# Deeper rings in the routed-expert loop of a fused attention and mixture-of-experts block

### Which function is being tuned?

```python
xn = layernorm(x)                                   # 4096 rows of 128
x  = x + attn(xn) + ffn(xn)
# ffn: a router picks the 2 best of 16 experts for each row
a  = silu(xn @ w1[e] + b1[e]) * (xn @ w3[e] + b3[e])    # 176 wide, two experts a row
y  = sum over the 2 experts of weight * (a @ w2[e] + b2[e])
z  = silu(xn @ sw1 + sb1) * (xn @ sw3 + sb3) @ sw2 + sb2   # shared expert, all rows
# attn: per-position, per-head diagonal scores, softmax over the 16 sequences, times a sum of values
```

### What was edited?

The loop runs four steps past its last up product instead of two: the activation turn belongs to step p-2, the down product to p-4. The ring of `ra` gets three pairs of places; the banks of turned activations and of down products become two each. The rows of step p+2 are turned into columns 352 to 480 of the banks that the up products of step p use, right behind them, and the two share one semaphore. ScalarE copies them out ahead of its Silu. Five of the last dispatch scatters get waits on the last shared-expert products and the first two up products of the loop. The loop's additions move two steps later.

```diff
-X_BANK, AT_BANK, DN_BANK = (2, 5, 5, 5, 5, 6), 7, 4
+X_COL, AT_BANK, DN_BANK = F2, (5, 7), (6, 4)
-ADD_AT = tuple(range(64, 84))
+ADD_AT = tuple(range(68, 88))
-PACE_Z = {11: 1, 16: 2, 24: 3, 33: 4, 41: 5, 48: 6}
-PACE_T = {12: 1, 19: 2, 26: 3, 35: 4, 43: 5, 50: 6}
+PACE_Z = {11: 1, 16: 2, 24: 3, 33: 4, 41: 5, 48: 6, 58: 7, 60: 8}
+PACE_T = {12: 1, 19: 2, 26: 3, 35: 4, 43: 5, 50: 6, 61: 7}
+PACE_R = {59: 1, 62: 2}
...
-            for p in range(-1, NP + 2):
+            for p in range(NP + 4):
...
         def x_bank(p):
-            return PS[:, X_BANK[p if p < 4 else 4 + p % 2], 0:width(p) * P]
+            if p < 2:
+                return PS[:, AT_BANK[p], 0:2 * P].rearrange("p (b e) -> p b e", e=P)
+            return PS[:, UP_BANK[p % 2]:UP_BANK[p % 2] + width(p), X_COL:X_COL + P]
...
+                            if n in PACE_R:
+                                pool.wait_ge(r_up, PACE_R[n])
                             pool.indirect_dma_start(xslot, ...)
...  # VectorE
                 if has(p):
                     dve.wait_ge(r_sg, p + 1)
-                    dve.tensor_tensor(ra[:, q:q + w, :], sg[:, q:q + w, :], ups(p, F, F2), ALU.mult).then_inc(r_a, 1)
+                    dve.tensor_tensor(ra[:, k:k + w, :], sg[:, q:q + w, :], ups(p, F, F2), ALU.mult).then_inc(r_a, 1)
                 if has(p + 2):
                     low(p + 2)
-                if has(p - 2):
-                    w, v = width(p - 2), 2 * (p - 2) % UN
-                    dve.wait_ge(r_dn, p - 1)
+                if has(p - 4):
+                    w, v = width(p - 4), 2 * (p - 4) % UN
+                    dve.wait_ge(r_dn, p - 3)
                     dve.tensor_tensor(yb[:, v:v + w, :], ...)
...  # ScalarE
                     act.wait_ge(r_up, p + 1)
+                    if has(p + 2):
+                        upper(p + 2)
                     act.activation(sg[:, q:q + w, :], ups(p, 0, F), ACT.Silu).then_inc(r_sg, 1)
-                if has(p + 2):
-                    upper(p + 2)
-                if has(p - 1):
+                if has(p - 2):
...  # TensorE, after the up products of step p
-                    ins.then_inc(r_up, 1)
+                    if has(p + 2):
+                        ins = turn_rows(p + 2)
+                    ins.then_inc(r_up, 1)
-                if has(p + 2):
-                    turn_rows(p + 2)
-                if has(p - 1):
-                    (wait r_a, r_att; turn the activations of p - 1)
-                if has(p - 2):
-                    (wait r_y; down products of p - 2)
+                if has(p - 4):
+                    b = p % 2
+                    pe.wait_ge(r_att, p - 3)
+                    if p > 5:
+                        pe.wait_ge(r_y, p - 5)
+                    (down products of p - 4, into DN_BANK[b])
+                if has(p - 2):
+                    pe.wait_ge(r_a, p - 1)
+                    (turn the activations of p - 2, into AT_BANK[p % 2])
```

More of the change, by code:

```diff
@@ L209, in build @@
         sg = prod_w[:, 2 * P:2 * P + 4 * F].rearrange("p (b w) -> p b w", b=4)
-        ra = sS[:, 0].rearrange("p c w -> p (c w)")[:, 0:4 * F].rearrange("p (b w) -> p b w", b=4)
+        ra = sS[:, 0].rearrange("p c w -> p (c w)")[:, 0:6 * F].rearrange("p (b w) -> p b w", b=6)
         yb = fw[:, UN * ROW:UN * (ROW + P)].rearrange("p (u e) -> p u e", e=P)
@@ L797, in low @@
                 q, w = 2 * (p % 2), width(p)
-                dve.wait_ge(r_xh, p + 1)
-                dve.tensor_tensor(rxl[:, q:q + w, :].rearrange("p b e -> p (b e)"), x_bank(p),
-                                  rxh[:, q:q + w, :].rearrange("p b e -> p (b e)").bitcast(F32), ALU.subtract).then_inc(r_xl, 1)
+                dve.tensor_tensor(rxl[:, q:q + w, :], x_bank(p), rxh[:, q:q + w, :].bitcast(F32), ALU.subtract).then_inc(r_xl, 1)
             def run(p):
                 if has(p):
-                    q, w = 2 * (p % 2), width(p)
+                    q, k, w = 2 * (p % 2), 2 * (p % 3), width(p)
                     dve.wait_ge(r_sg, p + 1)
-                    dve.tensor_tensor(ra[:, q:q + w, :], sg[:, q:q + w, :], ups(p, F, F2), ALU.mult).then_inc(r_a, 1)
+                    dve.tensor_tensor(ra[:, k:k + w, :], sg[:, q:q + w, :], ups(p, F, F2), ALU.mult).then_inc(r_a, 1)
                 if has(p + 2):
                     low(p + 2)
-                if has(p - 2):
-                    w, v = width(p - 2), 2 * (p - 2) % UN
-                    dve.wait_ge(r_dn, p - 1)
-                    dve.tensor_tensor(yb[:, v:v + w, :], PS[:, DN_BANK, 0:w * P].rearrange("p (b e) -> p b e", e=P),
+                if has(p - 4):
+                    w, v = width(p - 4), 2 * (p - 4) % UN
+                    dve.wait_ge(r_dn, p - 3)
+                    dve.tensor_tensor(yb[:, v:v + w, :], PS[:, DN_BANK[p % 2], 0:w * P].rearrange("p (b e) -> p b e", e=P),
                                       RX[:, v:v + w, CWT:CWT + 1].to_broadcast([P, w, P]), ALU.mult).then_inc(r_y, 1)
@@ L828, in add_rows @@
                 dve.tensor_tensor(o, rows, o, ALU.add).then_inc(s_l2 if k else s_l1, 1)
-            low(0)
-            for p in range(-1, NP + 2):
+            for p in range(2):
+                dve.wait_ge(r_xh, p + 1)
+                low(p)
+            for p in range(NP + 4):
                 if p == 0:
@@ L983, in upper @@
                 q, w = 2 * (p % 2), width(p)
-                act.wait_ge(r_tp, p + 1)
-                act.activation(rxh[:, q:q + w, :].rearrange("p b e -> p (b e)"), x_bank(p), ACT.Copy).then_inc(r_xh, 1)
+                return act.activation(rxh[:, q:q + w, :], x_bank(p), ACT.Copy)
             def run(p):
@@ L990, in run @@
                     act.wait_ge(r_up, p + 1)
+                    if has(p + 2):
+                        upper(p + 2)
                     act.activation(sg[:, q:q + w, :], ups(p, 0, F), ACT.Silu).then_inc(r_sg, 1)
-                if has(p + 2):
-                    upper(p + 2)
-                if has(p - 1):
-                    b, w = (p - 1) % 2, width(p - 1)
-                    act.wait_ge(r_at, p)
-                    if p == 1:
+                if has(p - 2):
+                    b, w = p % 2, width(p - 2)
+                    act.wait_ge(r_at, p - 1)
+                    if p == 2:
                         act.wait_ge(k_r1, 1)
-                    act.activation(raT[0:FH, b, 0:2 * w * P], PS[0:FH, AT_BANK, 0:2 * w * P], ACT.Copy).then_inc(r_att, 1)
-            upper(0)
+                    act.activation(raT[0:FH, b, 0:2 * w * P], PS[0:FH, AT_BANK[b], 0:2 * w * P], ACT.Copy).then_inc(r_att, 1)
+            for p in range(2):
+                act.wait_ge(r_tp, p + 1)
+                upper(p).then_inc(r_xh, 1)
             steps(run, {0: lambda: z_copy(6), 1: lambda: z_copy(7)})
@@ L1202, in turn_rows @@
             def turn_rows(p):
-                if 2 <= p <= 4:
-                    pe.wait_ge(r_xl, p)
                 v = 2 * p
@@ L1207, in turn_rows @@
                 for i in range(width(p)):
-                    j = v + i
-                    ins = pe.transpose(x_bank(p)[:, i * P:(i + 1) * P], RX[:, j % UN, 1:P + 1], ident)
-                ins.then_inc(r_tp, 1)
+                    ins = pe.transpose(x_bank(p)[:, i, :], RX[:, (v + i) % UN, 1:P + 1], ident)
+                return ins
             def run(p):
@@ L1225, in run @@
                                             start=(k == 0), stop=(k == 2))
-                    ins.then_inc(r_up, 1)
                     if has(p + 1) and p % 2:
                         read_experts(p + 1)
-                if has(p + 2):
-                    turn_rows(p + 2)
-                if has(p - 1):
[L1232 to L1238, removed]
-                        for k in range(2):
-                            ins = pe.transpose(PS[0:FH, AT_BANK, (2 * i + k) * P:(2 * i + k + 1) * P],
+                    if has(p + 2):
+                        ins = turn_rows(p + 2)
@@ new lines, in run @@
+                    ins.then_inc(r_up, 1)
+                if has(p - 4):
+                    b = p % 2
+                    pe.wait_ge(r_att, p - 3)
+                    if p == 4:
+                        pe.wait_ge(s_za, NG)
+                    if p > 5:
+                        pe.wait_ge(r_y, p - 5)
+                    for i in range(width(p - 4)):
+                        e = value.pop(2 * (p - 4) + i)
+                        for k in range(2):
+                            n = FH + 1 - k
+                            ins = pe.matmul(PS[:, DN_BANK[b], i * P:(i + 1) * P], raT[0:n, b, (2 * i + k) * P:(2 * i + k + 1) * P],
+                                            w2b[0:n, k * P:NE * F2][:, bass.ds(e, P)], start=(k == 0), stop=(k == 1))
+                    ins.then_inc(r_dn, 1)
@@ L1241, in run @@
+                if has(p - 2):
+                    q = 2 * ((p - 2) % 3)
+                    pe.wait_ge(r_a, p - 1)
+                    for i in range(width(p - 2)):
+                        for k in range(2):
```

(6 more changed lines are left out.)

### Where does the old version spend its time?

The page is one execution under the profiler, slowest core; times in us unless marked ns, Lnnn a source line. Parts: engine busy times, 40 slices in busy tenths (PEclk is TensorE's granted clock), DMA queues, the critical chain, the costliest instruction groups (busy, mean ns, idle before and its releaser), DMA issues.

```text
span 219.2 us, 4106 instructions
## 1 busy us (share of the span) xinstructions
PE 202.5 (92%) x1177; PEld 155.4 (71%) x1177; DVE 156.7 (71%) x422; ACT 102.5 (47%) x228; POOL 158.3 (72%) x169
## 2 busy tenths in 40 slices
PE   7989989999999995989999999999999999999830
PEld 6755565555465641434799999999999999999610
DVE  5999899749997965475387887878445555777760
ACT  2356898522533246344464445544455544455210
POOL 8316757777778777777777777777777777777773
PEclk9999996999999998899999999999999999999996
DMA  6999299911779956411123533333343366936687
GB/s 163 362 399 403 36 196 213 247 54 57 174 158 289 232 169 171 136 54 54 54 69 84 143 116 108 103 111 119 99 117 113 114 183 186 314 99 199 233 271 246
DMA packets 26379, 36.44 MB, mean 166 GB/s; under 512 B 5139, under 2 KB 21395, under 8 KB 26099
## 3 DMA queue, kind: packets, MB, share of 16 engines
q1 hardware_dynamic: 20708, 22.85, 35.8%
q0 software_dynamic: 5104, 12.79, 20.1%
q10 hardware_dynamic: 544, 0.52, 0.7%
HBM read 21.79 MB, written 14.35 MB: 165 GB/s over the span
## 4 chain that ended last, share of the span: by engine, by line
PE 68%; POOL 9%; DVE 8%; issue 6%; DMA 5%; ACT 2%; POOLq 0%; DVEq 0%
PE PS L1224 16%; PE PS L1255 14%; PE PS L1089 10%; PE PS L1240 7%; POOL xslot L468 5%; POOL ydram L478 4%; PE PS L1068 4%; PE PS L1069 4%; PE PS L1209 4%; DVE XR L505 2%; DMA xslot<-XR,idx 2%; PE PS L1037 2%; PE PS L1056 2%; PE PS L1077 2%; PE PS L1078 2%
## 5 line engine op out<-in xcount | busy, mean ns | idle before, releaser
L478 POOL DMA_INDIRECT ydram<-fw x79 | 77.3, 979 | 24.1 <-issue 19.8
L468 POOL DMA_INDIRECT xslot<-XR,idx x64 | 65.8, 1028 | 22.3 <-issue 17.7
L1255 PE MATMUL PS<-w2b,sS 89*128 (+1 forms) x316 | 42.0, 275 | 1.0 <-DVE fw L812 1.0
L991 ACT ACTIVATE prod<-PS 128x352 f32<-128x352 f32 (+1 forms) x40 | 18.4, 460 | 48.0 <-PE PS L1224 48.0
L1255 PEld LDWEIGHTS PS<-w2b,sS 89*128 89x128 f32 (+1 forms) x316 | 38.4, 191 | 1.4 <-issue 1.4
L806 DVE TENSOR_TENSOR sS<-prod,PS 128x352 f32<-128x352 f32 (+1 forms) x40 | 20.6, 516 | 23.0 <-ACT prod L991 22.0
L1224 PE MATMUL PS<-w13h,rxh 128*128 x79 | 29.2, 370 | 0.0
L1089 PE MATMUL PS<-sS,sw 128*128 128x512 f32 (+1 forms) x48 | 25.5, 675 | 2.7 <-DVE sS L657 2.7
L1224 PE MATMUL PS<-w13l,rxh 128*128 x79 | 25.5, 323 | 0.0
L1224 PE MATMUL PS<-w13h,rxl 128*128 x79 | 25.4, 322 | 0.0
L999 ACT ACTIVATE sS<-PS 88x512 f32<-88x512 f32 (+1 forms) x40 | 23.5, 588 | 1.0 <-PE PS L1240 0.6
(11 more groups left out here) (149 smaller groups left out, 321.0 us busy)
## 6 DMA issues: line engine op xcount, KB each, us to landing
fw<-xslot SPq DMA_DIRECT2D x79, 72.0 KB, 1.9
fw<-wdram SPq DMA_DIRECT2D x1, 2816.0 KB, 9.9
fw<-in_w POOLq DMA_DIRECT2D x1, 2816.0 KB, 17.3
X<-in_x SPq DMA_DIRECT2D x8, 256.0 KB, 5.3
XR<-ydram SPq DMA_DIRECT2D x4, 512.0 KB, 4.6
w2b<-in_w SPq DMA_DIRECT2D x1, 1536.0 KB, 12.3
xnT<-ydram SPq DMA_DIRECT2D x3, 512.0 KB, 4.6
out<-X SPq DMA_DIRECT2D x5, 256.0 KB, 4.2
```

The lines of the kernel that those rows point to most:

```text
L468: pool.indirect_dma_start(xslot, bass.IndirectOffsetOnAxis(ap=idx[:, k, t:t + 1], axis=0), XR[:, t, :], None).then_inc(d_sc[k][h][q], 16)
L478: pool.indirect_dma_start(ydram, bass.IndirectOffsetOnAxis(ap=RX[:, v, TOK:TOK + 1].bitcast(I32), axis=0), yb[:, v, :], None).then_inc(d_y ...
L991: act.activation(sg[:, q:q + w, :], ups(p, 0, F), ACT.Silu).then_inc(r_sg, 1)
L1255: ins = pe.matmul(PS[:, DN_BANK, i * P:(i + 1) * P], raT[0:n, b, (2 * i + k) * P:(2 * i + k + 1) * P], w2b[0:n, k * P:NE * F2][:, bass.ds( ...
```

### How fast was the old version?

| quantity | value |
|---|---|
| median of 3 runs | 221.63 us (220.88 to 223.18) |
| profiled execution, its own time | 221.0 us |
| its span | 219.2 us |
| PE busy | 202.5 us (92%) |
| POOL (GpSimd) busy | 158.3 us (72%) |
| DVE (VectorE) busy | 156.7 us (71%) |
| ACT (ScalarE) busy | 102.5 us (47%) |
| 79 scatters to `ydram`, line 478 | 77.3 us busy, 24.1 us idle before them |

### What did the forecast say?

It took GpSimd, issuing a scatter every 1.27 us without a gap from 95 us on, to set the time. The later first result added 2.2 us to 221.63, giving 223.8 us, range 222.4 to 225.2.

### Did it help?

Slower: a run takes 2.2% more time than it did.

| | before | after |
|---|---|---|
| median | 221.5 us (220.26 to 223.18) | 227.18 us (224.81 to 229.84) |
| ratio to before, 95% interval | | 1.0216 (1.0164 to 1.0267) |
| span of the profiled execution | 219.2 us | 225.5 us |
| PE, POOL busy | 202.5, 158.3 us | 204.5, 158.2 us |
| first and last result scatter start | 114.64, 214.76 us | 115.71, 221.60 us |

The kernel became 2.2% slower. The two profiled spans differ by 6.3 us. The first result scatter starts 1.07 us later, the way from the first to the last one is 105.89 us instead of 100.12 us (5.77 us more), and what follows the last one is 0.54 us shorter. So most of the loss arises inside the loop, after GpSimd has started on results.

A forecast was written before the change was run, and what follows sets the result against it.

The forecast's parts named there:

- neither rate changes: In the loop, GpSimd and TensorE keep their work and so their pace: 2.54 us for two scatters, 2.51 us a step.
- deeper rings: In the loop, deeper rings could remove TensorE's waits, but these were said to be nearly absent already.
- five new waits: Ahead of the last dispatch scatters: met before reached, as scatter 62 starts at 112.00 us, the second up product ends near 109.
- The late first result: At the loop's start, first result done near 116.55 us; GpSimd starts near 116.8 instead of 114.64, moving the end about 2.2 us.
- The sum: For the whole kernel, 221.63 us plus about 2.2 us for the later first result gives 223.8 us, range 222.4 to 225.2.

### Why was the prediction wrong?

The measured outcome: 227.18 us against 221.5 us in the medians, a ratio of 1.0216 (1.0164 to 1.0267). The main cause is the ring of 20 row blocks, which the change left as it was while it made every result two steps later. A slot is reloaded only after its result scatter has landed. Before, six steps of 2.51 us lay between the step that makes a result and the next turn of rows out of its slots; now four. In the traces, 12.9 us passed from the end of a result to that turn before the change, and 7.7 us after it. Out of these come the wait for GpSimd (the second scatter of a pair began about 2.2 us behind the result), the scatter's landing (2.4 us in the median) and the load's landing (1.9 us in the median), 6.5 us by this estimate. So about 1.2 us are left, and whenever one of the transfers is later than that, TensorE stands still, and so do the results. With a ring of 24 blocks, which gives the two steps back (12.7 us from result to turn), the changed kernel took 1.0023 of the time before (0.9969 to 1.0077); with a ring of 16 blocks, which takes two steps away (about 8 us), the kernel before took 1.0231 (1.0130 to 1.0331). A ring of 24 in the kernel before was worth nothing (0.9977).

- "The change alters no amount of work on either engine, so neither rate changes": this is the step that failed. The work is the same, but the rate of a loop is also bounded by the circle through its buffers. TensorE's waits for row loads went from none to five with 3.6 us in all, and the result scatters took 105.89 us from first to last instead of 100.12 us. The prediction compared TensorE's 2.51 us and GpSimd's 2.54 us a step and never counted the steps from a result to the reuse of its row slot.
- That deeper rings could remove hardly any TensorE wait, as there were nearly none: right. But only the rings inside the core's own engines got deeper. The one that goes through DRAM, scatter out and load back, became shorter in effect.
- That the five new waits put ahead of the last dispatch scatters are met before they are reached: right. These scatters follow one another in the profile with no more than the usual 0.3 us between them, and without the new waits the changed kernel was no faster (1.0248 of before).
- The late first result, estimated to move the end by 2.2 us, as GpSimd never catches up: the mechanism is in the profile, its price is not settled. VectorE began the first result at 115.02 us instead of 112.74 us, and GpSimd waited 2.13 us instead of 0.30 us ahead of it, 1.83 us of it new. With the ring of 24 blocks that gap and two smaller ones behind it were still there, 2.67 us beyond the usual idle time, and yet the kernel was only 0.23% over before, 0.5 us, with an interval from -0.7 to 1.7 us; the medians of the same rounds lie 1.9 us apart. In that run's profile 3.3 us followed the start of the last scatter, instead of 4.4 us before, so a part came back at the end. The rest was not isolated.
- The sum came out short: 223.8 us with a range up to 225.2 us. The missing term, put at nothing, is TensorE's waits for row loads and what follows from them: with the ring of 24 blocks the result scatters took 101.01 us from first to last instead of 105.89 us, so the short ring cost 4.9 us there. The profile has a part of it that is not waiting: behind the wait of 2.06 us the granted clock was 0.58 in the next 4 us, and the eight down matmuls took 1.92 us instead of 1.06 us.
- What made the longest wait: the ring, together with four fetches of 512 KB of result rows in the last part of the loop. The scatter that freed the slot took 4.44 us to land, the load behind it 4.24 us. In a run that leaves these fetches out, and so a part of the work, TensorE's longest wait was 0.77 us, and the time 1.0095 of before; the scatter of the same block still took 4.1 us, the load 2.9 us. The Trainium skill, "DMA: Bandwidth & Descriptors", section "Issuing engines are not separate DMA queues", says that transfers started by SyncE and GpSimd run on the same 16 DMA engines and interleave. The trace fits it, with those engines 0.94 busy from 188.70 to 190.80 us, where TensorE stood still. The kernel before had the same fetches, its DMA engines were as busy (0.94 from 184 to 190 us), and its transfers were slow too: the scatters of the same two blocks took 3.90 and 3.64 us to land, the loads behind them were issued at 183.22 and 184.08 us, and their last recorded arrival is at 188.09 us, 0.8 us ahead of the turn at 188.91 us. Its ring had just enough slack.
- What made shorter waits: now and then a scatter lands late without any fetch, in both kernels. In the kernel before the 12th, 22nd, 32nd and 42nd result scatter took 3.3 to 3.6 us by their last recorded arrival, and no TensorE wait followed; in the changed kernel two that took 4.2 and 3.3 us stand ahead of the waits of 0.29 us (at 134.22 us) and 0.38 us (at 159.95 us). Why they land late was not looked into.

Left open: how the remaining loss divides between the late first result and waits that come without the fetches; and how much of the gain without the fetches is due to the work left out, as the kernel before was not timed without them. With a ring of 22 blocks the changed kernel took 1.0112 of before (1.0004 to 1.0219), an interval that overlaps that of 24 blocks.

### What carries over to other kernels?

When a pipeline is made deeper, count for every ring the steps from the event that frees a slot to the use that needs it again, and lengthen the rings that the added depth eats up, above all those that go through DRAM. Set the time that these steps leave against the slowest transfers in the trace and not the median ones: here the kernel before came within 0.8 us of a wait without showing any. Two engines with the same time a step say nothing of that circle. To test it, give the ring its steps back in the new kernel and take them from the old one: if both times follow, the ring is the cause.

### What did the runs show of the hardware?

Behind a wait of 2.06 us in the changed kernel TensorE's granted clock was 0.58 over the following 4 us, and behind one of 2.04 us in the kernel before with a ring of 16 blocks it was 0.57; in the run without the fetches, whose longest wait in that stretch was 0.77 us, it stayed at 1.00. The length of one wait alone did not decide it: in the changed kernel without the new waits of the dispatch scatters, a wait of 2.04 us was followed by a clock of 1.00 for 2.4 us, and only behind a second wait, of 1.58 us, did it fall (0.50 from 196 to 198 us). What decides between these cases no run here shows. The Trainium skill, "TensorE: Matmul & The Clock Gate", section "HAM oscillation — how this bites in real kernels", tells of waits for DMA that put the clock to its lower level. The trace agrees in kind, here with waits of about 2 us.
